# Attention inverse: the three transposes of Z moved from TensorE and ScalarE to VectorE

**Profiler page.** How to read it: one execution, slowest core, us unless ns; L and a number is a source line. 1 busy time by engine, 2 the same in 40 slices (tenths; PEclk the granted TensorE clock), 3 DMA queues, 4 the chain that set the end, 5 groups by cost and what they waited for, 6 DMA issues and landing times.

```text
span 5824.6 us, 137298 instructions
## 1 busy us (share of the span) xinstructions
PE 5600.2 (96%) x34948; PEld 5200.9 (89%) x34949; DVE 2554.7 (44%) x5543; ACT 1839.7 (32%) x3614; POOL 3173.7 (54%) x2320
## 2 busy tenths in 40 slices
PE   8999999999996799999999999999999999999998
PEld 7888888888885799999999999999999999999998
DVE  6888888888887222222222222222222222222222
ACT  3222222222221333333333333333333333333333
POOL 4566556565655455455555555555555555555554
PEclk9999999999998899999999999999999999999999
DMA  2001010101000454555455555545555555454554
GB/s 79 31 27 33 22 33 22 33 22 33 27 29 23 126 108 106 120 106 121 106 122 109 118 110 116 112 106 119 109 114 114 111 117 108 104 122 105 122 110 101
DMA packets 258543, 503.60 MB, mean 86 GB/s; under 512 B 118434, under 2 KB 118691, under 8 KB 249700
## 3 DMA queue, kind: packets, MB, share of 16 engines
q0 software_dynamic: 138640, 287.15, 26.5%
q1 hardware_dynamic: 119764, 214.95, 11.1%
HBM read 320.47 MB, written 181.48 MB: 86 GB/s over the span
## 4 chain that ended last, share of the span: by engine, by line
PE 67%; issue 0%; DMA 0%; ACT 0%; DVE 0%; ACTq 0%; SPq 0%; POOL 0%; POOLq 0%
PE bank L1501 20%; PE bank L1503 20%; PE bank L1502 20%; PE bank L1495 4%; PE bank L1522 3%; DMA slot_b<-slots 0%; DMA xg<-h_rows,slot_b 0%; ACTq L1434 0%; POOL out L1392 0%; DVE xlo L1309 0%; ACT xhi L1448 0%; ACT y L1464 0%; SPq L1264 0%; ACTq L1433 0%; DVE hlo L1319 0%
## 5 line engine op out<-in xcount | busy, mean ns | idle before, releaser
L1501 PE MATMUL bank<-whi,xhi 128*128 x4352 | 1515.1, 348 | 10.4 <-issue 6.0
L1502 PE MATMUL bank<-wlo,xhi 128*128 x4352 | 1467.2, 337 | 0.0
L1503 PE MATMUL bank<-whi,xlo 128*128 x4352 | 1467.1, 337 | 0.0
L1392 POOL DMA_INDIRECT out<-y,slot_b x544 | 866.0, 1592 | 926.3 <-DMA out<-y,slot_b 632.0
L1385 POOL DMA_INDIRECT xg<-h_rows,slot_b x549 | 546.1, 995 | 859.5 <-DMA slot_b<-slots 446.2
L1314 DVE TENSOR_TENSOR hm<-sg,bank 128x384 f32<-128x384 f32 x544 | 301.4, 554 | 1619.5 <-ACT sg L1453 1619.5
L1319 DVE TENSOR_TENSOR hlo<-bank,hhi 128x384 fp32r<-128x384 f32 x544 | 303.3, 558 | 1295.8 <-ACT hhi L1458 1295.8
L1501 PEld LDWEIGHTS bank<-whi,xhi 128*128 128x128 f32 x4352 | 817.3, 188 | 31.6 <-issue 23.0
L1502 PEld LDWEIGHTS bank<-wlo,xhi 128*128 128x128 f32 x4352 | 818.2, 188 | 0.0
L1503 PEld LDWEIGHTS bank<-whi,xlo 128*128 128x128 f32 x4352 | 816.7, 188 | 0.0
L1299 POOL TENSOR_TENSOR wlo<-raw,whi 128x3072 f32 (+1 forms) x128 | 697.1, 5446 | 55.2 <-ACT whi L1427 39.1
(11 more groups left out here) (203 smaller groups left out, 8239.9 us busy)
## 6 DMA issues: line engine op xcount, KB each, us to landing
raw<-in_w_experts SPq DMA_DIRECT2D x66, 2304.0 KB, 9.7
x<-in_x SPq DMA_DIRECT2D x66, 256.0 KB, 2.7
out<-x SPq DMA_DIRECT2D x64, 256.0 KB, 3.1
h_rows<-h SPq DMA_DIRECT2D x64, 256.0 KB, 3.3
slot_b<-slots SPq DMA_DIRECT2D x549, 1.0 KB, 1.7
xg<-h_rows,slot_b POOLq DMA_INDIRECT x549, 3.8
out<-y,slot_b POOLq DMA_INDIRECT x544, 4.8
slots<-pay,posi POOLq DMA_INDIRECT x512, 2.1
```

The lines of the kernel that those rows point to most:

```text
L1392: pool.indirect_dma_start(out_d, bass.IndirectOffsetOnAxis(ap=slot_b[:, j, 0:1], axis=0), y[:, j % 4, :], None, compute_op=ALU.add).then_i ...
L1501: nc.tensor.matmul(out, hi, w_hi[:, bass.ds(at, width)], start=start, stop=False)
L1502: nc.tensor.matmul(out, hi, w_lo[:, bass.ds(at, width)], start=False, stop=False)
L1503: return nc.tensor.matmul(out, lo, w_hi[:, bass.ds(at, width)], start=False, stop=stop)
```

**Timings so far.**

| What | Value |
|---|---|
| median of 3 timed runs | 5828.25 us (5827.8 to 5830.45) |
| span of the profiled execution (it has no separate time) | 5824.6 us |
| attention part, 0 to 1828 us: PE busy | 1703.63 us |
| the same: DVE busy | 1536.59 us |
| the same: ACT busy | 432.38 us |
| the same: POOL busy | 1050.14 us |
| whole span: PE, DVE, ACT, POOL busy | 96%, 44%, 32%, 54% |

**Task.**

```python
A0 = jnp.tril(-(jnp.einsum('bhnid,bhnjd->bhnij', k_beta, k) * L[None, :, None]), -1)
eye = jnp.eye(C, dtype=jnp.float32)
M = eye - A0
A = solve_triangular(M, jnp.broadcast_to(eye, M.shape), lower=True, unit_diagonal=True)
v = A @ v
k_cumdecay = A @ (k_beta * decay_exp)
...
out + (o @ W_read.T)      # then layernorm, top-8 routing over 64 experts, expert FFN
```

**Change tried.** VectorE's `transpose` turns each 32x32 block by itself. The new `turn_z` does this on a whole 128x512 tile of `Z` (SBUF) into `ZT` (SBUF), once per level, right behind the step that finishes `Z`. The TensorE transposes `transpose_z1` and `level_t` and the ScalarE copies `take_ZT1` and `take_ZT` go, with their semaphores. The products keep their size and their places.

```diff
 # ScalarE, slot
-                each(inverse, take_ZT1)
...
-                for tile in inverse:
-                    take_ZT(tile, 0)
...
-                for tile in inverse:
-                    take_ZT(tile, 1)
 # VectorE
+            def turn_z(tile, l):
+                n, s = no(tile), tile[1]
+                dve.wait_ge(Z_d[l - 1] if l else Z1_d, n + 1)
+                if not l:
+                    need(dve, ZU_p[LEVELS - 1], n - 1)
+                dve.transpose(ZT[:, s % 2, :], Z[:, s, :]).then_inc(ZT_d[l], 1)
...
                 each(inverse, first_z)
+                for tile in inverse:
+                    turn_z(tile, 0)
                 each(place, take_ranks)
...
                 horners(0, 2)
+                for tile in inverse:
+                    turn_z(tile, 1)
                 each(scan, new_values)
...
                 horners(1, 2)
+                for tile in inverse:
+                    turn_z(tile, 2)
                 each(scan[b], low_oT)
 # TensorE
             def transpose_h(tile):
-                need(pe, ZT1_d, n - 1)
+                need(pe, attnT_d, n - 1)
...
             def product_zu(tile, l):
-                if l:
-                    pe.wait_ge(ZT_d[l - 1], n + 1)
-                else:
-                    pe.wait_ge(ZT1_d, n + 1)
+                pe.wait_ge(ZT_d[l], n + 1)
+                if not l:
                     need(pe, Z_d[LEVELS - 1], n - 1)
...
                 each(scan[a], read_state)
-                each(inverse, transpose_z1)
                 each(scan[b], read_state)
                 zu(0)
...
                 each(scan[b], corrected_values)
-                zt(0)
                 each(prep[a], values)
                 zu(1)
...
                 each(scan[a], projection)
-                zt(1)
                 each(prep, transpose_k)
                 zu(2)
```

More of the change, by code:

```diff
@@ L260, in attention_and_routing @@
                 "posi_d payid_d tok_d").split())
-        Z1_d, T1_p, ZT1_d = sem("Z1_d"), sem("T1_p"), sem("ZT1_d")
-        ZU_p, zuT_d, T_p, ZT_d = (sems(m, LEVELS) for m in ("ZU_p", "zuT_d", "T_p", "ZT_d"))
+        Z1_d = sem("Z1_d")
+        ZU_p, zuT_d, ZT_d = (sems(m, LEVELS) for m in ("ZU_p", "zuT_d", "ZT_d"))
         H_p, H_d = ([sems(f"{m}{l}_", 3) for l in range(LEVELS)] for m in ("H_p", "H_d"))
@@ L500, in exp_beta @@
                 act.activation(eb[:, s, :], eb[:, s, :], ACT.Exp, scale=-1.0).then_inc(eb_d, 1)
[L502 to L510, removed]
             def take_ks(tile):
@@ L941, in product_h @@
                 last.then_inc(H_p[l][j], 1)
[L943 to L948, removed]
             def read_state(tile):
@@ L1046, in h @@
                         product_h(tile, l, j)
-                def zt(l):
-                    for tile in inverse:
-                        level_t(tile, l)
                 a, b = slice(0, 1), slice(1, 2)
```

**After the run.** Slower: a run takes 0.72% more time than it did.

| What | Before | After |
|---|---|---|
| median of 4 timed runs | 5828.02 us (5826.3 to 5830.45) | 5871.67 us (5866.35 to 5873.92) |
| ratio of after to before, 95% interval | | 1.0072 (1.0058 to 1.0086) |
| span of the profiled execution | 5824.6 us | 5868.4 us |
| mean slot (one round of the attention), the same 22 slots in a row | 57.2 us | 58.6 us |

The kernel became 43.65 us slower (5871.67 - 5828.02). The expert part kept its length (3902.5 us before and 3900.7 us after, from its first product to the end); the difference lies in the attention part.

The account below looks back on a forecast made before the run. The prediction took TensorE and VectorE, both busy and in program order, to bound the attention part, with ScalarE no limit. Start 0.5, middle 0.8 and tail 1.3 made 2.6 us per slot, times 32 +83: 5911 us, range 5855 to 5975.

Parts of the forecast that it names:

- The price of a transpose: VectorE transpose of 128x512: 681 ns like the nearest operation, 0.63 us back to back; 1.3 us per level, 3.8 per slot.
- Where it lands: Added time within an attention slot: about 0.5 us at its start, 0.8 in the middle, 1.3 later, 2.6 in sum.
- the middle: Second turn: VectorE waits 0.80 us for TensorE, which gets 1.0 us earlier, absorbing part of 1.3: about +0.8 us.
- the tail: From second level's end to third level's last step: VectorE runs without recorded wait, so the third turn adds 1.3 us.
- The start at 0.5 us: Slot's start: turns precede rank sums and first mask, for which TensorE already waits; saved copies give back some: about +0.5 us.
- Times 32: +83 us: Whole attention part: 2.6 us per slot over 32 slots adds 83 us, giving 5911 us.
- The strongest way to the other side: Attention products wait on TensorE-ScalarE round trip; turns fill VectorE's waits; 3 us per slot saved, 96 us, 5732 us; faster 0.13.

**Why the prediction held, and which of its steps did not.**

The prediction said 5911 us within 5855 to 5975; it was 5871.67. The time lies in the range, but only half of the forecast +83 us came (+43.65), and two steps of the sum failed. That the time still fell into the range is in part luck: a cost of 48 us and a gain of 54 us, neither of them foreseen, nearly cancel.

The measured +43.65 us has three parts, each the difference of two runs. A slot is one of the 32 rounds of the attention part. First, with TensorE's clock kept up behind its wait at the slot's start, by eight unused TensorE transposes put into that wait, the changed kernel took 5824.05 us; the kernel before, with VectorE's code moved by 50 idle fills so that its loop-head wait goes, took 5775.17 us. These 49 us are what six VectorE transposes per slot cost, net of what the sixteen TensorE transposes and six ScalarE copies that stay out save. Second, without those eight unused transposes the changed kernel took 5871.67 us: 48 us more, the lowered clock. Third, the change moved VectorE's code, and a wait at the head of its loop went by chance: that gives back 54 us (5829.21 to 5775.17 in the kernel before). 49 + 48 - 54 = 43. The parts hold in this order and need not be the same in another: in the changed kernel the loop-head wait, brought back, cost 36 us and not 54. So the main cause of the slowdown is VectorE time in program order (49 us) plus a half-rate TensorE behind a new idle stretch (48 us), and the code's place (54 us) hides more than either. Compared where neither kernel has the loop-head wait, the change costs 96 us (5871.67 - 5775.17).

Step by step:

- **The price of a transpose** was taken from another 128x512 operation, 681 ns, and from 0.63 us back to back. It measured 686 ns, and 1.29 us for a pair. Right.
- **Where it lands: 0.5 us at the slot's start, 0.8 in the middle, 1.3 in the tail, 2.6 in all.** The VectorE transposes alone, added to the kernel before without its loop-head wait and with the TensorE transposes and ScalarE copies kept, made a slot 0.3, 0.5 and 1.1 us longer in these places, 1.9 in all (55.0 to 56.9 us; from the start times in the timelines). So all three were forecast too high. The tail's 1.1 us is near the 1.3 us forecast, but VectorE isn't free of waits there, as the prediction's argument needs it to be: in 18 of 23 slots of the kernel before and 18 of 22 after, one small instruction of about 0.2 us takes up to 2.5 us and ends 0.03 to 0.06 us behind GpSimd's `kdw` products. It counts as busy, so no wait is recorded. How much of the turns this hidden wait took up, no run parts.
- **The start at 0.5 us: this step failed.** The prediction saw that the turns stand ahead of the rank sums for which TensorE's second state read (its product with the running state `S` for the second tile of the pair) waits, and priced the delay alone. TensorE then idles for 2.36 us in every slot, since the transposes that had stood there are gone too, and in 18 of 22 slots its clock falls to 0.50; there the first products of the inverse took over 2.1 us instead of 1.95. In the four slots in which the clock stayed at 1.00 behind the same wait, the slot was no longer than with the wait filled (57.3 us in three of them and 55.1 us in one; with the wait filled 57.1 to 57.5 us, and about 55 us in every sixth). Between the changed kernel and the same kernel with the wait filled, the start grows by 1.6 us (11.0 against 9.4 us up to the first subtraction of the inverse), and the time by 48 us. Filling a part of the wait (1.50 us are left), or putting the rank sums ahead of the turns (5823.93 us), takes all of it back.
- **"Times 32: +83 us": this step failed too.** It took everything else in the slot as unchanged. The kernel before had a wait of 2.3 to 2.5 us at the head of VectorE's loop body, 25.8 us in 11 waits, which nothing in the profile released. It goes with the loading of code: with VectorE's code moved by 50 idle fills and the rest as it was, the wait and the loop's instruction packets went (95 to 41 in that queue); with the changed kernel's code moved on by 82 instructions they came back (97 packets, 26.4 us in 11 waits, 5907.48 us). In the kernel before, each of the 11 waits has a packet that starts about 0.4 us into it. The change puts 46 more instructions ahead of the loop and 16 into it, counted in the source, and that was enough.
- **The strongest way to the other side** was that the full 3 us of TensorE per slot come off. The prediction set against it that VectorE has no wait in the tail, which the small instruction held beside GpSimd contradicts. Left out with nothing in their place, the transposes and copies were indeed worth 2.6 us a slot; 1.8 of them lie in the tail, where VectorE then gets past that instruction before GpSimd starts, and no slot has it stretched any more. Beside the turns they were not worth it: between the turns added on top of everything (5834.89 us) and the changed kernel with its wait filled (5824.05 us) the ratio to the kernel before falls by only 0.15%, about 9 us, and the mean slot is 56.9 us in both.

What stays open: how code of one length comes to stay loaded or not was not followed to the addresses; how much of the 54 us is the loop-head wait itself and how much the slow products of TensorE behind it; and how GpSimd holds the small VectorE instruction. The instruction packets are of about 8 KB (0.78 MB by 95). The Trainium skill, "Runtime: NRT & Kernel Launch", section "Instruction fetch mechanics", says that a branch to code outside the window that is loaded must wait for a fetch; the runs agree, with a wait of 2.4 us in each loop turn that has packets and none in the loops without. It gives blocks of 16 KiB; the packets measured here are half of that.

**What to carry to other kernels.**

When work moves off TensorE, look at what its queue does in the place that falls empty: here an idle stretch of 2.4 us in each slot cost more behind itself, in half-rate products, than the late operation did. On an engine that runs a loop, suspect a wait at the loop's head that nothing released of hanging on where the code lies, as it did here; compare two versions only after checking that both have it or neither, since it can be worth more than the change. A stretch without recorded waits can hide one: look for a small instruction that takes ten times its usual time. And a saving and a cost measured one at a time, in us per slot against the kernel before without its loop-head wait (2.6 saved, 1.9 added), need not add up (3.6 lost, and 1.9 with the clock kept).

**What the runs showed of the hardware.**

Eight TensorE transposes that nothing reads made the changed kernel 47.6 us faster, by keeping the granted clock at 1.00 at the slot's start, where it had been 0.50 in 18 of 22 slots. Fifty VectorE fills ahead of the first load made the kernel before 54 us faster, by moving the code of a loop; the wait that went is 2.4 us a turn, and in 10 of 23 slots TensorE's first products ran slow behind it. A VectorE instruction on 128x8 elements, 0.17 us long by itself, took 2.39 us beside two GpSimd products of 128x512 and ended with them.
